# Cross-attention with value matmuls in pairs of key tiles, maxima in the second row-score tile, and queries copied without a scratch tensor

**Trace summary.** The page is one execution under the profiler, slowest core; times in us unless marked ns, Lnnn a source line. Parts: engine busy times, 40 slices in busy tenths (PEclk is TensorE's granted clock), DMA queues, the critical chain, the costliest instruction groups (busy, mean ns, idle before and its releaser), DMA issues.

```text
span 395.5 us, 5071 instructions; the slowest of 8 cores (386.6 to 395.5 us)
## 1 busy us (share of the span) xinstructions
PE 367.1 (93%) x1826; PEld 225.3 (57%) x1826; DVE 289.6 (73%) x432; ACT 196.8 (50%) x356; POOL 223.8 (57%) x93
## 2 busy tenths in 40 slices
PE   2999999889979999998998998999899999999992
PEld 2888999665446535544654654554344333378881
DVE  2684669855937896897799689687667646994984
ACT  4665702025725665665666566466456696611000
POOL 0000600000994899699789879979945949970000
PEclk9988999989969999999999999999779999999997
DMA  6999997910510140060033013004392140000121
GB/s 193 288 309 313 245 282 191 226 51 2 144 46 0 55 135 2 0 186 3 1 98 91 0 47 90 1 2 133 135 335 117 25 191 0 2 0 2 53 106 53
DMA packets 17708, 41.06 MB, mean 104 GB/s; under 512 B 2448, under 2 KB 3984, under 8 KB 17424
## 3 DMA queue, kind: packets, MB, share of 16 engines
q1 hardware_dynamic: 17680, 40.71, 34.8%
HBM read 31.79 MB, written 8.39 MB: 102 GB/s over the span
## 4 chain that ended last, share of the span: by engine, by line
PE 71%; DVE 16%; issue 6%; DMA 4%; ACT 1%; SPq 0%; DVEq 0%
PE sc_q L429 13%; PE sc_k L483 12%; PE out_misc L494 11%; PE out_misc L393 9%; DVE junk L834 7%; PE sc_q L408 5%; PE sc_k L393 3%; PE out_misc L454 3%; PE sc_q L574 3%; PE out_misc L574 3%; PE sc_k L574 3%; PE sc_k L454 2%; PE sc_q L412 2%; DMA q_stack<-q_scratch 2%; DVE wo_hi L884 1%
## 5 line engine op out<-in xcount | busy, mean ns | idle before, releaser
L760 POOL TENSOR_TENSOR probs<-probs 128x1024 f32<-128x1024 f32 x84 | 204.4, 2454 | 87.3 <-PE out_misc L494 68.6
L834 DVE CUSTOM_DVE_ANT_0 junk<-sc_q,mask_q 128x1024 bf16<-128x1024 f32 x128 | 153.3, 1221 | 56.8 <-PE sc_q L429 50.6
L687 ACT ACTIVATE probs<-sc_k 128x512 f32<-128x512 f32 x236 | 128.4, 597 | 89.8 <-PE sc_k L483 88.8
L483 PE MATMUL sc_k<-q_stack,k_stack 98*128 98x512 f32 x236 | 86.9, 445 | 1.0 <-ACT probs L687 1.0
L429 PE MATMUL sc_q<-k_stack,q_stack 96*128 96x512 f32 x256 | 78.4, 412 | 9.8 <-DVE neg_max_t L841 4.6
L483 PEld LDWEIGHTS sc_k<-q_stack,k_stack 98*128 98x128 f32 x236 | 41.1, 196 | 64.1 <-ACT probs L687 52.0
L494 PE MATMUL out_misc<-probs,v_sb 128*32 128x512 f32 x512 | 70.8, 626 | 0.1
L429 PEld LDWEIGHTS sc_q<-k_stack,q_stack 96*128 96x128 f32 x256 | 48.2, 197 | 24.1 <-issue 5.2
L753 POOL MEMSET k_stack<- 2x8192 f32 x1 | 6.9, 6940 | 42.1 <-DVE wv_lo L814 42.1
L494 PEld LDWEIGHTS out_misc<-probs,v_sb 128*32 128x32 f32 x512 | 10.3, 109 | 21.2 <-issue 20.4
L393 PE MATMUL out_misc<-x_hi,wq_hi 128*128 128x512 f32 x48 | 19.5, 407 | 2.7 <-DVE neg_max_t L841 1.8
(11 more groups left out here) (112 smaller groups left out, 465.0 us busy)
## 6 DMA issues: line engine op xcount, KB each, us to landing
q_stack<-q_scratch SPq DMA_DIRECT2D x24, 256.0 KB, 3.8
ctx_raw<-ctxT SPq DMA_DIRECT2D x16, 256.0 KB, 9.3
wq_raw<-wq SPq DMA_DIRECT2D x8, 512.0 KB, 7.7
wo_raw<-wo SPq DMA_DIRECT2D x8, 512.0 KB, 9.1
x_raw<-xT SPq DMA_DIRECT2D x4, 512.0 KB, 10.1
mask_q<-mask SPq DMA_DIRECT2D x4, 512.0 KB, 10.6
q_scratch<-q_out_hi SPq DMA_DIRECT2D x8, 256.0 KB, 2.0
q_scratch<-q_out_lo SPq DMA_DIRECT2D x8, 256.0 KB, 2.5
```

The costliest lines, as they stand in the source:

```text
L483: nc.tensor.matmul(k_bank(x, s, h), k_stack[0:R, x, s * P:(s + 1) * P], q_stack[x % 3][0:R, h], start=True, stop=True).then_inc(k_scored, 1)
L687: nc.scalar.activation(probs[:, s, h], k_bank(x, s, h), ACT.Exp).then_inc(exp_done, 1)
L760: nc.gpsimd.tensor_tensor(flat(to)[:, cols], flat(tile)[:, cols], flat(to)[:, cols], ALU.add).then_inc(key_added, 1)
L834: nc.vector.tensor_tensor_reduce(out=junk[r % 2][:], in0=sc_q[r % 2][:], in1=mask_q[:, t], scale=1.0, scalar=LOWEST, op0=ALU.add, op1=ALU.max,
```

**Old kernel.**

- time, median of 3 runs: 393.19 us (392.96 to 396.32)
- time of the profiled execution: 397.3 us
- span of its slowest core, 6: 395.5 us
- spans of the other seven cores: 386.6 to 390.1 us
- mean granted clock, core 6; the others: 0.957; 0.968 to 0.985
- TensorE (PE) matmuls busy: 367.1 us, 93% of the span
- VectorE (DVE) busy: 289.6 us, 73%
- GpSimd (POOL) busy: 223.8 us, 57%
- ScalarE (ACT) busy: 196.8 us, 50%

**Task.**

```python
q = hidden_state @ Wq + bq
k = encoder_hidden_state @ Wk + bk
v = encoder_hidden_state @ Wv + bv
q = q.reshape(b, l, KVH, GROUPS, HD).transpose(0, 2, 3, 1, 4)   # KVH 8, GROUPS 4, HD 32
k = k.reshape(b, s, KVH, HD).transpose(0, 2, 1, 3)
v = v.reshape(b, s, KVH, HD).transpose(0, 2, 1, 3)
scores = jnp.einsum('bkgld,bksd->bkgls', q, k) * scale
scores = scores + encoder_attention_mask[:, :, None, :, :]
attn = jax.nn.softmax(scores, axis=-1)
out = jnp.einsum('bkgls,bksd->bkgld', attn, v)
out = out.transpose(0, 3, 1, 2, 4).reshape(b, l, H)
x = out @ Wo + bo + hidden_state
mu = jnp.mean(x, axis=-1, keepdims=True)
var = jnp.var(x, axis=-1, keepdims=True)
return (x - mu) * jax.lax.rsqrt(var + EPS) * gamma + beta
```

**Modification.** The value matmuls of two key tiles are issued together in steps 0, 2, 4 and 6 of a round (`VALUES_AT`); only the last round keeps one batch in each step from step 1 on. In odd steps, the first score row of a later head and the quarter of a query projection stand between the two pairs of key scores instead of behind them. The turned maxima go to `sc_q[1]` instead of `sc_q[0]`, so that the wait for them stands ahead of row 1 of the next head instead of row 0, and step 5 holds one row less. The split of a head's outputs on VectorE moves from step 6 to step 5, behind the first maximum there, and the split of the query weights moves ahead of a step's maxima. The projected queries go from `q_out_hi` and `q_out_lo` to `q_stack` in 12 copies for each head instead of two stores to a scratch tensor and three loads from it.

```diff
-NORM_AT, SCALE_AT, SPLIT_AT = [5] * 7 + [3], [5] * 7 + [4], [6] * 7 + [5]
+NORM_AT, SCALE_AT, SPLIT_AT = [5] * 7 + [3], [5] * 7 + [4], [5] * 7 + [5]
...
-ROWS_AT = [(1, 3, 2, 2, 1, 2, 2, 3)] * 5 + [(1, 3, 2, 2, 1, 3, 2, 2), (1, 2, 2, 2, 2, 0, 0, 0), (0,) * 8]
+VALUES_AT = ((6, 7), (), (0, 1), (), (2, 3), (), (4, 5), ())
+ROWS_AT = [(1, 3, 2, 2, 1, 1, 3, 3)] * 6 + [(1, 2, 2, 2, 2, 0, 0, 0), (0,) * 8]
...
-SUMS_AT = [(4,)] * (NX - 3) + [(3, 4), (3, 3, 3)]
+SUMS_AT = [(4,)] * (NX - 3) + [(4, 4), (3, 3, 3)]
...
         def max_bank(x):
 
-            return misc if x == 0 else sc_q[0]
+            return misc if x == 0 else sc_q[1]
...
-            def store_q(m):
-                sp.wait_ge(q_out2, m + 1)
-                for part, src in enumerate((q_out_hi, q_out_lo)):
-                    sp.dma_start(q_scratch[m, part], f32(src[:])).then_inc(q_stored, 16)
-
-            def stack_q(m):
-
-                sp.wait_ge(q_stored, 32 * (m + 1))
+            def stack_q(m):
+
+                sp.wait_ge(q_out2, m + 1)
                 if m == 0:
                     sp.wait_ge(k_projected, 4)
                 wait(sp, k_scored, EXPS * (m - 2))
-                for row, part in enumerate((0, 0, 1)):
-                    src = q_scratch[m, part].rearrange("(h d) l -> d h l", d=D)
-                    sp.dma_start(f32(q_stack[m % 3][row * D:(row + 1) * D]), src).then_inc(q_loaded[m % 3], 16)
+                for row, part in enumerate((q_out_hi, q_out_hi, q_out_lo)):
+                    for h in range(HEADS):
+                        sp.dma_start(f32(q_stack[m % 3][row * D:(row + 1) * D, h]), f32(part[h * D:(h + 1) * D])).then_inc(q_loaded[m % 3], 16)
...
-                    if x > 1:
-                        pe.wait_ge(max_ready, x)
+                elif r == 1 and x > 1:
+                    pe.wait_ge(max_ready, x)
...
+            def values(x, s):
+                for tile in (s - 1,) if x == LAST and s > 0 else VALUES_AT[s]:
+                    if tile < s:
+                        times_v(x, tile)
+                    elif x > 0:
+                        times_v(x - 1, tile)
...
-                    if s > 0:
-                        times_v(x, s - 1)
-                        if x == LAST:
-                            sum_last(s)
-                    elif x > 0:
-                        times_v(x - 1, ST - 1)
-                    if x > 0 and len(SUMS_AT[x - 1]) == 1 and s == SUMS_AT[x - 1][0]:
-                        sum_keys(x - 1, 0)
+                    values(x, s)
+                    if x == LAST and s > 0:
+                        sum_last(s)
+                    if 0 < x < LAST:
+                        sums(x - 1, s)
+                    between = s % 2 == 1 or (x, s) == (0, 0)
+                    if between:
+                        begin_ahead(x, s, rows)
                     if s == TURN_AT and x < LAST:
                         turn_max(x + 1)
-                    if (x, s) == (0, 0):
-                        begin_ahead(x, s, rows)
                     if not wide(x, s):
                         score_k(x, s, 2)
                         score_k(x, s, 3)
-                    if (x, s) != (0, 0):
+                    if not between:
                         begin_ahead(x, s, rows)
-                    for ahead_x, r in rows[1:2]:
+                    for ahead_x, r in rows[1:]:
                         score_q(ahead_x, r)
...
             def q_out(m):
                 act.wait_ge(q_projected, m + 1)
-                wait(act, q_stored, 32 * m)
+                if m > 0:
+                    act.wait_ge(q_loaded[(m - 1) % 3], ring(m - 1, 3, 192))
...
-                        for ahead_x, r in ahead(x, s):
+                        for n, (ahead_x, r) in enumerate(ahead(x, s)):
                             maximum(ahead_x, r)
+                            if n == 0 and s == SPLIT_AT[x] and x > 0:
+                                split_o(x - 1)
+                        if s == SPLIT_AT[x] and 0 < x < LAST and not ahead(x, s):
+                            split_o(x - 1)
...
-                        if s == WQ_LO_AT and x + Q_FIRST < NX:
-                            split_wq(x + Q_FIRST)
```

More of the change, by code:

```diff
@@ L109, in cross_attention @@
     dram = lambda name, shape: nc.dram_tensor(name, shape, F32, kind="Internal").ap()
-    q_scratch, k_scratch = dram("q_scratch", [NX, 2, P, CH]), dram("k_scratch", [2, E, L])
+    k_scratch = dram("k_scratch", [2, E, L])
     stats_dim = nc.vector.BN_STATS_DIM
@@ L206, in cross_attention @@
         q_out1, q_out2, k_out1, k_out2, v_added = sem("q_out1"), sem("q_out2"), sem("k_out1"), sem("k_out2"), sem("v_added")
-        q_stored, k_stored, k_loaded = sem("q_stored"), sems("k_stored", 2), sems("k_loaded", 4)
+        k_stored, k_loaded = sems("k_stored", 2), sems("k_loaded", 4)
         bks_set, consts_set, ones_set = sem("bks_set"), sem("consts_set"), sem("ones_set")
@@ L328, in _ @@
             load_mask(1)
-            store_q(0)
             load_mask(2)
@@ L343, in _ @@
             stack_k(1)
-            store_q(1)
             stack_q(1)
@@ L353, in _ @@
                 if x + 2 < NX:
-                    store_q(x + 2)
                     stack_q(x + 2)
@@ L420, in score_q @@
                 if r == 0:
-                    pe.wait_ge(q_loaded[x % 3], ring(x, 3, 48))
+                    pe.wait_ge(q_loaded[x % 3], ring(x, 3, 192))
                     pe.wait_ge(k_loaded[K_SET_OF[x]], 48)
@@ L481, in score_k @@
                     pe.wait_ge(q_maxed, ALL_ROWS)
-                    pe.wait_ge(max_ready, NX)
                 nc.tensor.matmul(k_bank(x, s, h), k_stack[0:R, x, s * P:(s + 1) * P], q_stack[x % 3][0:R, h],
@@ L531, in begin_ahead, with sums @@
                         q_terms(m, Q_AT.index(s))
+            def values(x, s):
[4 more added lines that the diff above has]
+                        times_v(x - 1, tile)
+            def sums(x, s):
+                for n, at_s in enumerate(SUMS_AT[x]):
+                    if at_s == s:
+                        sum_keys(x, n)
             pe.wait_ge(v_added, ST)
@@ L558, in _ @@
                         score_k(x, s, 3)
-                    if (x, s) != (0, 0):
+                    if not between:
                         begin_ahead(x, s, rows)
-                    for ahead_x, r in rows[1:2]:
+                    for ahead_x, r in rows[1:]:
                         score_q(ahead_x, r)
[L563 to L568, removed]
+                    if x == LAST:
+                        sums(x - 1, s)
             def project(t, g, n):
@@ L882, in early_wo @@
                 elif k == 2:
-                    dve.wait_ge(q_stored, 32 * NX)
+                    dve.wait_ge(q_loaded[LAST % 3], ring(LAST, 3, 192))
                 nc.vector.tensor_copy(wo_first[k][:], wo_raw[:, k]).then_inc(wo_early_done, 1)
@@ L935, in rounds @@
                             scale_out(x - 1)
-                        if s == SPLIT_AT[x] and x > 0:
+                        if s == SPLIT_AT[x] and x == LAST:
                             split_o(x - 1)
+                        if s == WQ_LO_AT and x + Q_FIRST < NX:
+                            split_wq(x + Q_FIRST)
                         for half in range(2):
```

**Predicted.** The prediction took TensorE, busy 93% of the span, to set the pace in the rounds over the eight key/value heads. Its sum was 393.2 - 9.2 - 5.5 - 1.5 + 8 = 385 us, between 377 and 393.

**Outcome.** The kernel now needs 6.1% more time.

The changed kernel takes 418.46 us (median of 4 runs, 417.89 to 421.22), against 394.01 us for the kernel before (392.96 to 396.32): a ratio of 1.061, with an interval of 1.054 to 1.067. It is about 24 us slower, where 385 us were forecast.

The account below looks back on a forecast made before the run.

Parts of the forecast that it names:

- The merge: Value matmuls in the rounds: each merge of two batches saves 0.33 us of TensorE's time, 28 times, 9.2 us less.
- The tile of the maxima: Row 0 of the next head no longer waits for the turned maxima: most of 4.6 us goes.
- the earlier split of the outputs: On VectorE: about 1 us more gained, counted with the turned maxima as 5.5 us less together.
- The direct copies: Query copies replace a round trip through memory: 2.5 us of wait on the slowest core, less on others; 1.5 us less.
- The exponentials: Odd steps without a value batch between score pairs: TensorE waits for ScalarE, estimated at 11 us, counted as 8 us more.
- strongest way to a slower kernel: Exponentials delay all four odd steps per round by 0.9 us: 21.6 us lost, about 399 us; over 1% slower had 0.09.

**Why the prediction was wrong.**

It forecast 385 us (377 to 393) and the kernel took 418.46 us, on the other side of the 394.01 us before.

**The main cause had no term.** The change moves VectorE's split of the query weights ahead of the score-row maxima of its step. The description of the change said so, and the sum passed over it. It is the largest single part of the loss: with the split put back behind the maxima and all else left as changed, the kernel took 405.85 us, 12.6 us less; and the kernel before with nothing but the split moved ahead took 410.03 us, 14.3 us more by its ratio. So it is both needed for about half of the 24 us and enough by itself to make them. The mechanism is in the trace. TensorE scores rows into two tiles, and each is free only when VectorE has taken its maximum, 1.21 to 1.23 us. In the changed kernel the split takes 3.27 us on the slowest core in four of the five rounds that have one. Put in front of the maxima, it finds both tiles full; TensorE, whose work goes in the order in which it was written, stops for 2.69 us in these four rounds, though key scores and value matmuls that need no maximum stand behind the blocked row. In the remaining one, round 1, the split took 1.21 us on six of the eight cores, and there TensorE stopped for about 0.5 us and the round was over 4 us shorter than on the two cores with the long split. Put behind the maxima, the split takes 2.3 us and no such stop follows: it runs while TensorE has other work.

**The pause costs twice.** Behind a stop of 2.69 us the granted clock was 0.66 of full speed over 5 us of unbroken work, a mixture of 2.4 and 1.2 GHz, and 16 value matmuls took 3.13 us instead of 1.85; behind the other three stops the mean of such a stretch was 0.57 to 0.67, and behind the stop of 0.5 us it stayed at 1.00. The Trainium skill (TensorE: Matmul & The Clock Gate, "What's actually happening") has the throttled state as the default, which activity lifts; the drop behind the stop and the return to 1.00 while TensorE was busy agree with that. The prediction priced waits at their own length only.

**The merge was priced rightly as matmul time and wrongly as time of the kernel.** The prediction held that two batches of value matmuls in a row cost 0.33 us less than two apart, and counted that for each of 28 merges, 9.2 us in all. Two batches in a row do take 1.85 us, with 0.66 us for the pair of scores behind. But with the split back in its place the kernel with merged batches took 405.85 us and the same kernel with single ones 401.28 us: merging lost 4.6 us. Over the rounds TensorE waited 8.2 to 8.7 us for row maxima with merged batches and 1.6 us with single ones. In the middle rounds these are two waits of 0.51 to 0.56 us each, which take back most of the 1.3 us that four merges would save: the rounds are 33.6 us long with merged batches and 33.4 with single ones. The 4.6 us are lost mainly in the last rounds, behind step 5 of round 5: there the chain goes through the maxima, and the granted clock falls behind that to a mean of 0.54 (core 2, 310 to 317 us), where the kernel with single batches keeps 1.00. A likely reason, which no run varied alone: a value batch in an odd step is also a pause for VectorE between two score rows; taken out of there, rows follow one another faster than the 1.2 us that a maximum takes, and the time saved comes back as waiting.

**The tile of the maxima: right kind, some half the size.** The prediction held that score rows would no longer wait for the turned maxima when these go to the other score-row tile, and had 4.6 us for that and about 1 us for the earlier split of the outputs. Alone, the tile gave a ratio of 0.994, about 2.3 us (2.8 by the medians). Of the wait 0.5 to 1.2 us stayed on the eight cores, and about 0.5 us came back as a longer wait for row maxima; what is then still missing lies within the interval of the ratio (0.991 to 0.997). The earlier split of the outputs was not tried alone.

**The direct copies: the size fits, the reason does not show.** The forecast was 1.5 us, from a shorter wait for the queries; the copies alone gave 0.8 us by the medians and about 2.4 us by the ratio (0.994, 0.991 to 0.997). But TensorE's wait for the queries was about 1.2 us on the mean of the eight cores both with the stores and loads and with the copies. Where the gain comes from no trace here shows, so that the number came near by luck as far as the reason goes.

**The exponentials: right kind, too large a price.** The prediction held that key scores would wait for ScalarE's exponentials where a value batch no longer stands between two pairs of them. It set 8 us for that, and made it its strongest way to a slower kernel. In the changed kernel TensorE waits 3.8 us for them, 9 times, where it waited 1.0 us before: about 0.5 us in step 5 of most rounds and nothing in step 3, where the prediction had about 0.5 us too. Its own figures leave less there: the pair of scores and the row behind it take 0.94 of the 1.15 us. The rows between the score pairs do help: without them, and with the split in its place, the kernel took 410.76 us instead of 405.85.

**What stays open.** The kernel with the split in its place and single batches is still 1.015 times the kernel before (1.004 to 1.027), about 6 us, although copies and tile gained some 1 to 3 us each when tried alone. So some 10 us belong, if these add up, to the new places of rows and projection, the new number of rows in steps 5 to 7 and the earlier split of the outputs. About 2 us of the 6 lie in the first interval between two turns of maxima, 32.6 to 35.2 us on the eight cores where the kernel before has 30.8 to 32.3. No run took these apart.

**What to carry to other kernels.**

An engine off the critical path that frees a buffer of the bottleneck is on the path at that moment: moving a long operation of it (here 2.4 to 3.3 us) ahead of the short ones that free the buffer (here 1.2 us) stops the bottleneck, whatever the engine's mean share (71 to 73% here). Before a saving of matmul time is counted, check that the next thing the engine meets in its order is ready sooner too; otherwise it is turned into waiting. And price every move in a diff, also one that looks like tidying.

**What the runs showed of the hardware.**

In the changed kernel the split of 128x1024 elements takes 1.21 to 1.23 us in the opening stretch, where GpSimd has no additions yet, and 3.27 us in round 3, where a pair of GpSimd additions started 0.21 us before it (timeline of GpSimd, start us, us):

```profile
204.71 4.76 POOL L759 TENSOR_TENSOR probs<-probs 128x1024 f32<-128x1024 f32 x2 [2.30 <-DVE probs L874]
210.71 5.70 POOL L759 TENSOR_TENSOR probs<-probs 128x1024 f32<-128x1024 f32 x2 [1.24 <-PE out_misc L486]
```

Two additions take 4.76 us undisturbed, so that one takes about 2.38 and the first of the second pair would end near 213.09; 1.21 us later is 214.30, and the split ended at 214.19. The second pair took 5.70 us, 0.94 longer, which is most of a split. In round 1 the split started first, 0.35 us ahead of a pair; it took 1.21 us, and the pair 5.45 us:

```profile
138.73 1.21 DVE L785 TENSOR_TENSOR wq_lo<-wq_raw,wq_hi 128x1024 fp32r<-128x1024 f32 x1
```

```profile
139.08 5.45 POOL L759 TENSOR_TENSOR probs<-probs 128x1024 f32<-128x1024 f32 x2 [0.69 <-PE out_misc L486]
```

On core 0 the same pair started 0.21 us ahead of the split, which took 3.26 us. So a few tenths of a microsecond between two starts decided there between a stop of TensorE of 0.5 us and one of 2.69.

The Trainium skill (SBUF — State Buffer, "SBUF: two separate sides") has VectorE, with two inputs in SBUF, and GpSimd share a pair of ports as an exclusive lock that the first holds for its whole instruction; these times agree with it.

The copies showed a second thing: in the direct form the queue issues twelve transfers at 0.53 to 0.59 us each, but for one of 1.12, before a last landing of 2.05 us (chain of the kernel with the copies alone, round 0). They took the queue about 7.4 us (111.16 - 103.72) for this head, and the whole form gained only 0.8 to 2.4 us.

```profile
103.72 0.53 SPq L310
...
106.19 0.59 SPq L310
...
106.83 1.12 SPq L310
...
111.16 2.05 DMA q_stack<-q_out_lo
```
